# Zero rows stored from 98 partitions in place of 3, and the scaling of three layer norms on ScalarE in place of VectorE

## Chip, cores and metric

One core of a Trainium2 chip runs the whole program; nothing is sent between cores. The metric is the device time of one execution in microseconds. The kernel before took 5707.07 us (median of 3 runs, 5700.09 to 5714.35).

## What is computed

Two transformer blocks over 32 batches of 100 query rows and 1444 context rows, width 256, 16 heads. `x` is `(32, 100, 256)` and `ctx_2048` is `(32, 1444, 256)`, both float32. The reference, cut to its last lines:

```
x = x + _L0_xattn_ref(_layernorm(x), ctx_2048, ...)            # cross attention
x = x + _L0_ffn_ref(_layernorm(x), lut, gate_idx, up_idx, down_idx)
x = x + _L1_xattn_ref(_layernorm(x), ctx_2048, mask, ...)      # queries and output quantised to 8 bits
x = x + _L1_ffn_ref(_layernorm(x), Wr, br, w1, b1, w2, b2, ...) # 12 experts, top 3
_layernorm: (x - mean) / sqrt(var + 1e-5), over the 256 columns
```

The first three norms, called q0, ffn and q1 in the kernel, are those that the change touches. The fourth is done elsewhere. The expert stage gathers rows into slots of a DRAM buffer, `xd_dram`; slots that no row fills must hold zeros, so the buffer is filled with zeros beforehand.

## The kernel before

The first phase takes nearly all of the time (from 0 to about 4980 us of the trace). It walks over the batches in pairs of slots, A and B, of 48 steps each (`G`, the variable `g`). Slot A of iteration b computes the layer 0 attention of batch b; slot B the layer 1 attention of batch b-1. Beside its main attention each slot prepares the next: it builds the keys and values for the other layer ("side"), and runs a chain of small steps (norm, projection, feed-forward, quantising) of which each has a step number in the tables `PE_A`, `ACT_B`, `DVE_B` and so on. Every engine runs its own copy of this order, step by step, and is held by semaphores only. Nothing is reordered at run time: an instruction that waits holds all that is behind it on its engine.

In each step TensorE computes scores (L675), ScalarE their exponentials (`probs`, L1008), GpSimd the low part that bf16 leaves (`rest`, L1224), and TensorE the weighted values (L694, L696). Alongside, TensorE computes score maxima in units (L742) into two PSUM banks, and VectorE reduces each (L1375); TensorE may be two units ahead of VectorE. The side batch's keys are built in six chunks: TensorE L715, ScalarE L1024, VectorE L1403 into `k_parts`, and SyncE then copies them to `khat` with 18 DMAs (`load_khat`, L500). The first maxima unit of the side batch (step 17) waits for all of `khat` and `qhat` of that batch (L730, L731).

SyncE issues all of these DMAs on one queue in one order. At the end of slot A come two small DMAs (L508) and then `zero_rows` (L511 to L515), which stores 393 rows of 512 bf16 zeros out of `zeros3`, a tile with 3 partitions, each of which is the source of 131 rows. Slot B then issues: eight small DMAs of `load_qhat` (L484, L486), `x_q` (L550), the 1536 KB store `c_dram<-c_parts` (L466), `x_in` (L556), and the 18 DMAs of `khat` (L500), the first of each three after a wait for its chunk of `k_parts`.

The norm: VectorE takes mean and variance (L1429, L1434) and adds epsilon (L1437), GpSimd raises it to the power -0.5 (`power`, L1228), and VectorE writes `y = (x - mean) * rstd` over 100 x 256 float32 (`norm_apply`, L1439 to L1441). The norm's last step stands at step 3 of slot A (q0), and at steps 14 (ffn) and 32 (q1) of slot B. TensorE transposes `y` at step 6 of slot A and step 15 of slot B; for q1 VectorE quantises `y` from step 33 on.

Of the kernel before, what the change touches and what calls it, by code (L numbers as in the profile page):

```python
# [26 lines left out]
F32 = mybir.dt.float32  # L27
BF16 = mybir.dt.bfloat16
I32 = mybir.dt.int32
ALU = mybir.AluOpType  # L30
ACT = mybir.ActivationFunctionType
AX = mybir.AxisListType

B, S, D = 32, 100, 256
# [12 lines left out]
TW = 256  # L47
SUBS = TW // 128
CT = (TOPK * B * S + (TW - 1) * E) // TW
ZERO_ROWS = 3 * (-(-CT * TW // (3 * B)))  # L50
SLOT_ROWS = ZERO_ROWS * B
EPS_LN, EPS_Q = 1e-5, 1e-8
MAGIC = 1.5 * 2.0 ** 23
# [19 lines left out]
SPLIT_AT = [20, 25, 28, 28, 36, 36]  # L73
PE_A = {'q0T': 6, 'q0': 7, 'q0N': 10, 'o1T': 13, 'wo1': 14}
PE_B = {'oT': 7, 'wo': 11, 'y1T': 15, 'ffn0': 20, 'ffn1': 22, 'ffn2': 25, 'down': 29, 'q1T': 37, 'q1': 38, 'q1N': 44}
ACT_A = {'q0T': 7, 'q0N': 10, 'o1T': 13}
ACT_B = {'oT': 9, 'y1T': 15, 'ffn0': 21, 'ffn1': 23, 'ffn2': 26, 'q1T': 37, 'q1N': 44}
DVE_A = {'stats': 1,
 'var': 2,
 'apply': 3,  # L80
# [48 lines left out]
def exists(b):  # L129
    return not isinstance(b, int) or 0 <= b < B  # L130
# [48 lines left out]
def program(nc, a, out, ctx, sem, sems):  # L179
    def sb(stack, name, shape, dt):  # L180
        return stack.enter_context(nc.sbuf_tensor(name, shape, dt))
# [3 lines left out]
    xd_dram = nc.dram_tensor("xd_dram", (SLOT_ROWS, 2 * D), BF16, kind="Internal").ap()  # L185
# [6 lines left out]
    half_neg = sb(ctx, "half_neg", [128, 32], F32)  # L192
# [3 lines left out]
    p1 = ExitStack()  # L196
# [6 lines left out]
    qhat = [sb(p1, f"qhat{i}", [128, NP, 2, S], BF16) for i in range(2)]  # L203
    q_parts = [sb(p1, f"q_parts{i}", [128, 2, 2, S], BF16) for i in range(2)]
    zeros3 = sb(p1, "zeros3", [3, NP, S], BF16)
    probs = sb(p1, "probs", [128, 4, 432], F32)
    rest = sb(p1, "rest", [128, 4, 432], BF16)
    mask_sb = sb(p1, "mask_sb", [S, TP], F32)
# [25 lines left out]
    stats = sb(p1, "stats", [S, 6], F32)  # L234
    mv = sb(p1, "mv", [S, 2], F32)
    veps = sb(p1, "veps", [S, 1], F32)
    rstd = sb(p1, "rstd", [S, 1], F32)
    x_q = sb(p1, "x_q", [S, D], F32)
    x_res = sb(p1, "x_res", [S, D], F32)
    x2_in = sb(p1, "x2_in", [S, D], F32)  # L240
    x1 = sb(p1, "x1", [S, D], F32)
    x2 = sb(p1, "x2", [S, D], F32)
    x3 = sb(p1, "x3", [S, D], F32)
    rec = sb(p1, "rec", [S, NP, 2], F32)
    o_n = sb(p1, "o_n", [S, D], F32)
    y = sb(p1, "y", [S, D], F32)
# [93 lines left out]
    const_ready = sem("const_ready")  # L340
# [26 lines left out]
    mask_ready = sem("mask_ready")  # L367
    ln_var = {k: sem(f"ln_var_{k}") for k in ("q0", "ffn", "q1")}
    ln_rstd = {k: sem(f"ln_rstd_{k}") for k in ("q0", "ffn", "q1")}
    steps = ("oT", "wo", "y1T", "ffn0", "ffn1", "ffn2", "down", "q1T", "q1", "q1N",  # L370
             "o1T", "wo1", "q0T", "q0", "q0N")
    pe = {k: sem(f"pe_{k}") for k in steps}
    cp = {k: sem(f"cp_{k}") for k in steps}

    dv = {k: sem(f"dv_{k}") for k in ("y1", "h0", "h1", "h2", "x1", "x2", "q1i", "q1n", "q1lo", "o1i", "x3", "y0", "q0n", "q0lo")}

    lk = {k: sem(f"link_{k}") for k in ("post0", "post1", "qprep0")}

# [45 lines left out]
    def _(sp):  # L424
# [85 lines left out]

        def zero_rows(b):  # L511

            rows = xd_dram.rearrange("(b p r) d -> b p r d", b=B, p=3)[b]
            zero = zeros3[:, :, :].rearrange("p j q -> p (j q)")[:, 0:2 * D].rearrange("p (u c) -> p u c", u=1)
            sp.dma_start(rows, zero.to_broadcast([3, ZERO_ROWS // 3, 2 * D])).then_inc(out_sem, 16)  # L515

        def slot_a(b):
            side, post, prep = b - 1, b - 2, b + 1
# [476 lines left out]
    def _(ac):  # L995
# [61 lines left out]
        def copy_T(key, b, dst, src=None):  # L1057
            ac.wait_ge(pe[key], b + 1)
            nc.scalar.activation(dst[:, :, :].rearrange("p k q -> p (k q)"), (ch if src is None else src)[:, 0:2 * S],
                                 ACT.Copy).then_inc(cp[key], 1)  # L1060

        def q_high(l, key, b):
# [2 lines left out]
            nc.scalar.activation(q_parts[l][:, :, 0, :], ch[:, 0:2 * S].rearrange("p (s q) -> p s q", s=2),  # L1065
                                 ACT.Copy, scale=1.0 / HD ** 0.5).then_inc(cp[key], 1)

        def chain_a(b, g):
            post, prep = b - 2, b + 1
            if exists(post) and g == ACT_A["o1T"]:  # L1070
                copy_T("o1T", post, qT, chb)
            if exists(prep):
                if g == ACT_A["q0T"]:
                    copy_T("q0T", prep, yT)
                if g == ACT_A["q0N"]:
                    q_high(0, "q0N", prep)

        def chain_b(b, g):
            if not exists(b):
                return  # L1080
            if g == ACT_B["oT"]:
                copy_T("oT", b, yT)
            if g == ACT_B["y1T"]:
                copy_T("y1T", b, yT)
            for f in range(3):
                if g != ACT_B[f"ffn{f}"]:
                    continue
                ac.wait_ge(pe[f"ffn{f}"], b + 1)
                if f == 2:
                    ac.wait_ge(dv["h0"], b + 1)  # L1090
                else:
                    wait(ac, dv["h2" if f == 0 else "h1"], b)
                nc.scalar.activation(ex[f % 2][:, :, :], ch[:, 0:4 * S].rearrange("p (n m q) -> p n m q", n=2, m=2)[:, :, 0, :],
                                     ACT.Tanh, scale=0.5)
                nc.scalar.activation(gu[f % 2][:, :, :, :].rearrange("p n m q -> p (n m q)"), ch[:, 0:4 * S],
                                     ACT.Copy).then_inc(cp[f"ffn{f}"], 1)
            if g == ACT_B["q1T"]:
                copy_T("q1T", b, qT, chb)
            if g == ACT_B["q1N"]:
                q_high(1, "q1N", b)  # L1100
# [101 lines left out]
    def _(po):  # L1202
# [11 lines left out]
        po.memset(rest[:, :, 4 * S:432], 0.0).then_inc(const_ready, 1)  # L1214
        po.memset(mask_sb[:, :], 0.0).then_inc(const_ready, 1)
        po.memset(zeros3[:, :, :], 0.0).then_inc(const_ready, 1)
        po.memset(half_neg[:, :], -0.5).then_inc(const_ready, 1)
        po.wait_ge(w_split, 1)
        po.memset(khat[0][:, :, :], 1.0).then_inc(const_ready, 1)
# [5 lines left out]

        def power(key, b):
            po.wait_ge(ln_var[key], b + 1)
            po.tensor_tensor(rstd[:, :], veps[:, :], half_neg[0:S, 0:1], ALU.pow).then_inc(ln_rstd[key], 1)  # L1228

        def chain_a(b, g):  # L1230
            if exists(b + 1) and g == POOL_AT["q0"]:
# [82 lines left out]
    def _(ve):  # L1314
# [121 lines left out]
            ln.ready()  # L1436
            ve.tensor_scalar(veps[:, :], mv[:, 1:2], EPS_LN, None, ALU.add).then_inc(ln_var[key], 1)  # L1437

        def norm_apply(src, key, b):  # L1439
            ve.wait_ge(ln_rstd[key], b + 1)  # L1440
            return ve.tensor_scalar(y[:, :], src[:, :], mv[:, 0:1], rstd[:, 0:1], ALU.subtract, ALU.mult)  # L1441

        def quantise(ln, src, done, part):

# [18 lines left out]
        def chain_a(b, g):  # L1463
            post, prep = b - 2, b + 1
            if exists(prep):
                if g == DVE_A["stats"]:
                    state["prep"] = Link(ve, lk["qprep0"], 2, prep)
                    ve.wait_ge(x_q_in, 16 * (prep + 1))
                    norm_stats(state["prep"], x_q)
                if g == DVE_A["var"]:  # L1470
                    norm_var(state["prep"], "q0")
                    state["prep"].end()
                if g == DVE_A["apply"]:
                    norm_apply(x_q, "q0", prep).then_inc(dv["y0"], 1)
                if g == DVE_A["q_nat"]:
                    ve.wait_ge(pe["q0"], prep + 1)
                    ve.tensor_tensor(q_nat[:, :], ch[0:S, 0:D], bq_r[0][:, :], ALU.add).then_inc(dv["q0n"], 1)
                if g == DVE_A["q_low"]:
                    q_low(0, "q0N", prep, dv["q0lo"])
            if exists(post):  # L1480
                if g == DVE_A["n0"]:
                    state["post"] = Link(ve, lk["post1"], L_POST1, post)
                    normalise(state["post"], 1, post, 0)
                if g == DVE_A["n1"]:
                    normalise(state["post"], 1, post, 1)
                for i in range(3):
                    if g == DVE_A[f"k{i}"]:
                        if i == 0:
                            ve.wait_ge(o_norm[1], post + 1)
                        quantise(state["post"], o_n, dv["o1i"], i)  # L1490
                if g == DVE_A["wo1"]:
                    ve.wait_ge(pe["wo1"], post + 1)
                    state["post"](lambda: ve.scalar_tensor_tensor(t1[:, :], ch[0:S, 0:D], s_q[:, 0:1], sw_r[1][:, :],
                                                                  ALU.mult, ALU.mult))
                    state["post"](lambda: ve.tensor_tensor(t1[:, :], t1[:, :], bo_r[1][:, :], ALU.add))
                if g == DVE_A["x3"]:
                    state["post"].ready()
                    state["post"].end()
                    ve.wait_ge(x2_in_s, 16 * (post + 1))
                    wait(ve, x3_out, 16 * post)  # L1500
                    ve.tensor_tensor(x3[:, :], x2_in[:, :], t1[:, :], ALU.add).then_inc(dv["x3"], 1)

        def chain_b(b, g):
# [17 lines left out]
            if g == DVE_B["var"]:  # L1521
                norm_var(ln, "ffn")
            if g == DVE_B["apply"]:
                norm_apply(x1, "ffn", b).then_inc(dv["y1"], 1)
            for f in range(3):
                if g != DVE_B[f"h{f}"]:
                    continue
# [11 lines left out]
                norm_stats(ln, x2)  # L1539
                norm_var(ln, "q1")  # L1540
            if g == DVE_B["apply2"]:
                ln(lambda: norm_apply(x2, "q1", b))
            for i in range(3):
                if g == DVE_B[f"k{i}"]:
                    quantise(ln, y, dv["q1i"], i)
            if g == DVE_B["q_nat"]:
                ve.wait_ge(pe["q1"], b + 1)
# [12 lines left out]
                ve.wait_ge(flag_mm, B + 3)  # L1560
                ve.tensor_scalar(mask_flag[:, :], kv_bank[0][0:1, 0:1], 0.0, None, ALU.is_gt).then_inc(flag_ready, 1)

        L_POST0, L_POST1 = 27 - 9, 10

        def slot(main, side, chain, b):
            (ml, mb), (sl, sb_) = main, side
# [211 lines left out]
GROUPS = (HT + 1) // 2  # L1778
AT_LOGITS, AT_TOP, AT_SUMS, AT_PLACES = 6, 7, 8, 9
N_DMA = 21  # L1780
N_CONST = 12
N_SMALL = 8
N_CST = 7
N_PRO = 5
# [39 lines left out]
```

## Time and profile before

| | |
|---|---|
| median of 3 runs | 5707.07 us |
| profiled execution | 5720.73 us |
| its span (first to last instruction) | 5719.0 us |
| mean granted TensorE clock | 0.863 |
| busy PE / DVE / POOL / ACT | 76% / 65% / 55% / 43% |
| zero stores | 32, at 447.4 us to 4926.2 us |

PE is TensorE's matmuls, PEld its weight loads, DVE VectorE, ACT ScalarE, POOL GpSimd, SP SyncE and SPq the DMAs that it issues. The granted clock is 1.00 for 2.4 GHz and 0.50 for 1.2 GHz. A releaser is the instruction whose semaphore ended a wait; "issue" stands where the trace shows no such instruction. Durations of one instruction include the time in which it has begun and is held by a port.

### The profile page before, as it was taken

What the parts mean: (1) busy time and instruction counts of PE and PEld (TensorE: products, weight loads), DVE (VectorE), ACT (ScalarE), POOL (GpSimd) and SP (SyncE); (2) the same over time, 40 slices, a digit from 0 to 9 for tenths busy, and PEclk for the clock granted to TensorE, in tenths of its full rate; (3) what the DMA queues carried; (4) which work ended last, traced back from release to release, by engine and by line L of the source; (5) the groups of instructions that cost most, each with busy time, mean ns of one, the idle gap of its engine ahead of it and who ended that gap; (6) DMA issues with size and microseconds to landing.
All of it is one profiled execution on the core that took longest, in us unless ns stands there. A gap on an engine that the chain in (4) does not pass through costs nothing.

```text
span 5719.0 us, 120295 instructions
## 1 busy us (share of the span) xinstructions
PE 4339.5 (76%) x46609; PEld 3170.1 (55%) x46825; DVE 3730.8 (65%) x6726; ACT 2470.1 (43%) x5046; POOL 3149.2 (55%) x3413
## 2 busy tenths in 40 slices
PE   2368888888888888888888888888887888616993
PEld 1245556666666656566666666565565556314662
DVE  6956777777776777777777777767677776451113
ACT  0334444444444444444444444444444444322330
POOL 1415556565655655565566666555565656363225
PEclk8578989898888999998899899988899998657995
DMA  3253333333333333333333333334333332332223
GB/s 79 84 126 76 76 76 76 75 76 74 73 73 70 74 72 72 75 76 76 76 76 76 76 76 76 76 72 76 76 76 73 76 76 44 66 132 97 67 67 98
DMA packets 398393, 444.65 MB, mean 78 GB/s; under 512 B 102764, under 2 KB 373956, under 8 KB 393732
## 3 DMA queue, kind: packets, MB, share of 16 engines
q1 hardware_dynamic: 387108, 398.74, 33.3%
q10 hardware_dynamic: 3520, 18.48, 1.2%
q0 software_dynamic: 7200, 19.67, 1.0%
q8 instruction: 381, 6.24, 0.5%
q14 instruction: 184, 1.51, 0.1%
HBM read 178.96 MB, written 95.72 MB: 48 GB/s over the span
## 4 chain that ended last, share of the span: by engine, by line
PE 48%; DVE 26%; issue 11%; POOL 10%; ACT 2%; DMA 2%; SPq 1%; DVEq 0%; POOLq 0%; ACTq 0%
DVE mx L1375 9%; PE bank L742 9%; PE bank L720 8%; POOL rest L1224 7%; PE bank L675 6%; PE bank L715 5%; PE bank L694 4%; PE bank L947 3%; PE bank L810 3%; DVE y L1441 3%; PE bank L696 3%; PE bank L759 2%; PE bank L962 2%; DVE k_parts L1403 2%; POOL xd_dram L1290 1%
## 5 line engine op out<-in xcount | busy, mean ns | idle before, releaser
L1224 POOL TENSOR_TENSOR rest<-probs 128x400 bf16<-128x400 f32 x3072 | 2757.4, 917 | 1951.6 <-ACT probs L1008 1947.9
L1375 DVE TENSOR_REDUCE mx<-bank 100x1 f32<-100x482 f32 (+1 forms) x3072 | 1907.1, 651 | 940.9 <-PE bank L742 928.9
L1008 ACT ACTIVATE probs<-bank 128x400 f32<-128x400 f32 x3072 | 1516.8, 503 | 2091.6 <-PE bank L675 2050.7
L742 PE MATMUL bank<-khat,qhat 128*100 128x482 bf16 (+1 forms) x3072 | 1214.0, 421 | 817.9 <-DVE mx L1375 403.0
L694 PE MATMUL bank<-v_mem,probs 128*128 128x33 bf16 (+1 forms) x12288 | 1207.3, 183 | 69.1 <-POOL rest L1224 62.5
L696 PE MATMUL bank<-v_mem,rest 128*128 128x33 bf16 (+1 forms) x12288 | 1177.2, 179 | 0.0
L675 PE MATMUL bank<-qhat,khat 128*128 128x200 bf16 x6144 | 1126.4, 268 | 29.4 <-DMA qhat<-m_parts 19.7
L694 PEld LDWEIGHTS bank<-v_mem,probs 128*128 128x128 bf16 (+1 forms) x12288 | 971.1, 99 | 249.2 <-POOL rest L1224 126.8
L742 PEld LDWEIGHTS bank<-khat,qhat 128*100 128x100 bf16 x3072 | 362.0, 128 | 997.1 <-DVE mx L1375 564.1
L696 PEld LDWEIGHTS bank<-v_mem,rest 128*128 128x128 bf16 (+1 forms) x12288 | 875.6, 100 | 64.4 <-issue 0.5
L675 PEld LDWEIGHTS bank<-qhat,khat 128*128 128x128 bf16 x6144 | 586.2, 107 | 308.6 <-issue 74.2
L720 PE MATMUL bank<-wv,c_parts 128*128 128x256 bf16 x4608 | 701.1, 294 | 1.6 <-DVE v_mem L1407 1.4
L715 PE MATMUL bank<-c_parts,wk 128*128 128x512 bf16 x2088 | 589.3, 383 | 37.9 <-DVE c_parts L1413 11.3
L720 PEld LDWEIGHTS bank<-wv,c_parts 128*128 128x128 bf16 x4608 | 487.3, 108 | 115.4 <-issue 20.1
L1403 DVE SCALAR_TENSOR_TENSOR k_parts<-bank,bk,k_parts 128x512 bf16<-128x512 f32 x384 | 285.1, 743 | 135.3 <-ACT k_parts L1024 135.3
L1031 ACT ACTIVATE v_mem<-bank 128x512 bf16<-128x512 f32 x384 | 239.2, 623 | 155.5 <-PE bank L720 146.0
L715 PEld LDWEIGHTS bank<-c_parts,wk 128*128 128x128 bf16 x2304 | 216.9, 100 | 155.8 <-DVE k_parts L1403 15.0
L1024 ACT ACTIVATE k_parts<-bank,bk 128x512 bf16<-128x512 f32 x384 | 263.8, 687 | 81.5 <-PE bank L715 30.1
L1407 DVE TENSOR_TENSOR v_mem<-bank,v_mem 128x512 bf16<-128x512 f32 x384 | 262.7, 684 | 54.9 <-ACT v_mem L1031 54.8
L1295 POOL TENSOR_TENSOR arena<-arena 128x1280 bf16<-128x1280 f32 x49 | 113.7, 2320 | 289.3 <-ACT arena L1186 289.3
L1744 DVE TENSOR_TENSOR acc<-bank,arena 128x256 f32<-128x256 f32 x98 | 41.6, 424 | 307.5 <-ACT arena L1176 307.5
L1186 ACT ACTIVATE arena<-bank,b1a 128x256 f32<-128x256 f32 x245 | 104.3, 471 | 214.8 <-PE bank L947 213.7
(245 smaller groups left out, 4103.9 us busy)
## 6 DMA issues: line engine op xcount, KB each, us to landing
khat<-k_parts SPq DMA_DIRECT2D x1152, 128.0 KB, 6.4
c_dram<-c_parts SPq DMA_DIRECT2D x32, 1536.0 KB, 6.3
c_parts<-c_dram SPq DMA_DIRECT2D x96, 512.0 KB, 4.2
ctx_t<-in_ctxT SPq DMA_DIRECT2D x32, 1444.0 KB, 6.2
v_mem<-in_mask ACTq DMA_DIRECT2D x32, 564.1 KB
arena<-in_w SPq DMA_DIRECT2D x24, 640.0 KB, 5.5
xd_dram<-zeros SPq DMA_DIRECT2D x32, 393.0 KB
acc<-xd_dram SPq DMA_DIRECT2D x49, 256.0 KB, 2.8
```

The lines of the kernel that those rows point to most:

```text
L675: last = te.matmul(o, khat[l][:, j, (t + n) * 128:(t + n + 1) * 128], qhat[l][:, j, :, :].rearrange("p s q -> p (s q)"), start=not masked, ...
L694: te.matmul(o, pb[0:r, 2 * c + 1:2 * c + 256:2], v, start=(t + n == 0 and s == 0), stop=False, skip_group_check=True)
L696: last = te.matmul(o, rest[0:r, g % 4, c:c + 128], v, start=False, stop=(t + n == KT - 1), skip_group_check=True)
L715: last = te.matmul(kv_bank[i % 2][:, :], wk[l][:, pw, k, s * 128:s * 128 + 128], c_parts[:, pc, k, c * 512:c * 512 + 512], start=(n == 0), ...
L720: last = te.matmul(kv_bank[i % 2][:, half * D:(half + 1) * D], c_parts[:, pc, k, t * 128:t * 128 + 128], wv[l][:, pw, k, :], start=(n == 0 ...
L742: te.matmul(o, qhat[l][:, j, s, :], khat[l][:, j, c * MC:c * MC + n], start=not masked, stop=True).then_inc(m_mm[l], 1)
L1008: nc.scalar.activation(probs[:, g % 4, 0:4 * S], sc_bank[g % 2][:, 0:4 * S], ACT.Exp).then_inc(exp_done[l], 1)
L1024: nc.scalar.activation(k_parts[:, s, 0, c * 512:c * 512 + 512], kv_bank[i % 2][:, :], ACT.Identity, bias=bk[l][:, s:s + 1]).then_inc(kv_hi ...
L1224: po.tensor_tensor(rest[:, g % 4, 0:4 * S], probs[:, g % 4, 0:4 * S], hi, ALU.subtract).then_inc(res_done[l], 1)
L1375: ve.tensor_reduce(mx3[:, h, s * 4 + jj, c:c + 1], mx_bank[u % 2][0:S, 0:min(MC, T - c * MC)], AX.X, ALU.max).then_inc(m_red[l], 1)
L1403: ve.scalar_tensor_tensor(k_parts[:, s, 1, c * 512:c * 512 + 512], kv_bank[i % 2][:, :], bk[l][:, s:s + 1], k_parts[:, s, 0, c * 512:c * 5 ...
L1407: ve.tensor_tensor(vhat[l][:, t:t + 2, :, HD:2 * HD], kv_bank[i % 2][:, :].rearrange("p (n h d) -> p n h d", n=2, h=H), vhat[l][:, t:t + 2 ...
```

## The change

The zero store takes its source from a new tile of 98 partitions, `zero_row`, and each partition is the source of 4 rows of the same size (392 rows in place of 393). For each of the three norms VectorE no longer writes `y`. It computes one column, `shift = -mean * rstd`, and ScalarE writes `y` as `Identity(rstd * x + shift)`. `rstd` and `shift` have a column for each norm. ScalarE's step stands at step 4 of slot A and at steps 14 and 32 of slot B. VectorE waits for `y` of q1 ahead of its first quantising step.

```diff
-ZERO_ROWS = 3 * (-(-CT * TW // (3 * B)))
+ZERO_ROWS = CT * TW // B
-ACT_A = {'q0T': 7, 'q0N': 10, 'o1T': 13}
-ACT_B = {'oT': 9, 'y1T': 15, ...}
+ACT_A = {'y0': 4, 'q0T': 7, 'q0N': 10, 'o1T': 13}
+ACT_B = {'oT': 9, 'y1': 14, 'y1T': 15, 'ffn0': 21, 'ffn1': 23, 'ffn2': 26, 'y2': 32, 'q1T': 37, 'q1N': 44}
+    zero_row = sb(p1, "zero_row", [ZERO_ROWS // 4, 2 * D], BF16)
-    rstd = sb(p1, "rstd", [S, 1], F32)
+    rstd = sb(p1, "rstd", [S, 3], F32)
+    shift = sb(p1, "shift", [S, 3], F32)
         def zero_rows(b):
-            rows = xd_dram.rearrange("(b p r) d -> b p r d", b=B, p=3)[b]
-            zero = zeros3[:, :, :].rearrange("p j q -> p (j q)")[:, 0:2 * D].rearrange("p (u c) -> p u c", u=1)
-            sp.dma_start(rows, zero.to_broadcast([3, ZERO_ROWS // 3, 2 * D])).then_inc(out_sem, 16)
+            rows = xd_dram.rearrange("(b p r) d -> b p r d", b=B, r=4)[b]
+            zero = zero_row[:, :].rearrange("p (u c) -> p u c", u=1)
+            sp.dma_start(rows, zero.to_broadcast([ZERO_ROWS // 4, 4, 2 * D])).then_inc(out_sem, 16)
+        def normed(key, src, b, done):                                  # ScalarE
+            ac.wait_ge(ln_shift[key], b + 1)
+            nc.scalar.activation(y[:, :], src[:, :], ACT.Identity, scale=rstd[:, ln_col[key]],
+                                 bias=shift[:, ln_col[key]]).then_inc(done, 1)
+            if exists(prep) and g == ACT_A["y0"]:
+                normed("q0", x_q, prep, dv["y0"])
+            if g == ACT_B["y1"]:
+                normed("ffn", x1, b, dv["y1"])
+            if g == ACT_B["y2"]:
+                normed("q1", x2, b, dv["y2"])
+        po.memset(zero_row[:, :], 0.0).then_inc(const_ready, 1)
-        def norm_apply(src, key, b):
+        def norm_shift(key, b):                                         # VectorE
             ve.wait_ge(ln_rstd[key], b + 1)
-            return ve.tensor_scalar(y[:, :], src[:, :], mv[:, 0:1], rstd[:, 0:1], ALU.subtract, ALU.mult)
+            ve.scalar_tensor_tensor(shift[:, ln_col[key]], mv[:, 0:1], -1.0, rstd[:, ln_col[key]],
+                                    ALU.mult, ALU.mult).then_inc(ln_shift[key], 1)
             for i in range(3):
                 if g == DVE_B[f"k{i}"]:
+                    if i == 0:
+                        ve.wait_ge(dv["y2"], b + 1)
                     quantise(ln, y, dv["q1i"], i)
```

## Rows read from the trace of the kernel before

**Rows 1.** The page: busy time of each engine, and granted clock in 40 slices.

```profile
PE 4339.5 (76%) x46609; PEld 3170.1 (55%) x46825; DVE 3730.8 (65%) x6726; ACT 2470.1 (43%) x5046; POOL 3149.2 (55%) x3413
PEclk8578989898888999998899899988899998657995
```

**Rows 2.** Waits: who waited for whom, us in total, times, longest.

```profile
PE bank L742 <- DVE mx L1375: 403.0, 536, 6.7
PE bank L742 <- issue: 398.5, 62, 13.7
```

**Rows 3.** Chain that ended last, 2100 to 2400 us: start us, us, what.

```profile
2218.61 2.90 DVE y L1441
2221.50 0.58 DVE mx L1375
2222.53 0.66 PE bank L720 x6
...
2225.00 11.23 issue
2236.23 1.01 PE bank L742 x2
2237.24 1.28 PE bank L720 x6
...
2307.74 2.44 issue
...
2371.74 11.26 issue
```

**Rows 4.** Timeline of SyncE, 2160 to 2300 us: start, us (of all merged), what, count.

```profile
2195.31 0.72 SPq L515 DMA_DIRECT2D xd_dram<-zeros  x1
2196.13 12.14 SPq L484 DMA_DIRECT2D qhat<-q_parts  x3
...
2214.94 0.37 SPq L466 DMA_DIRECT2D c_dram<-c_parts  x1
...
2215.85 13.92 SPq L500 DMA_DIRECT2D khat<-k_parts  x18
...
2280.65 1.92 SPq L484 DMA_DIRECT2D qhat<-q_parts  x3
...
2286.13 0.42 SPq L460 DMA_DIRECT2D ctx_t<-in_ctxT  x1
```

**Rows 5.** Stretches: us, busy of each engine, granted clock, DMA share, GB/s.

```profile
2197.00:2211.00 14.00, 12.36 (x120) 7.67 (x122) 10.04 (x17) 7.90 (x15) 7.62 (x9) 1.00 0.19 32
...
2216.00:2220.00 4.00, 3.12 (x30) 1.96 (x28) 3.97 (x8) 1.37 (x3) 2.45 (x4) 1.00 1.03 390
2220.00:2235.00 15.00, 2.87 (x36) 2.45 (x36) 5.03 (x9) 1.85 (x4) 3.06 (x4) 0.78 1.06 164
...
2236.00:2242.00 6.00, 5.77 (x39) 4.03 (x40) 2.48 (x5) 1.63 (x3) 1.08 (x2) 0.50 0.11 13
```

**Rows 6.** Zero stores: ns min/median/max of the issue, first and last start.

```profile
L515 SPq DMA_DIRECT2D xd_dram<-zeros x32: 712/717/727, 447.4 to 4926.2; - x32
```

**Rows 7.** Timeline of VectorE, 2200.7 to 2214 us: the last chunk of keys.

```profile
2213.00 0.75 DVE L1403 SCALAR_TENSOR_TENSOR k_parts<-bank,bk,k_parts 128x512 bf16<-128x512 f32 x1 [1.30 <-ACT k_parts L1024]
```

**Rows 8.** Stretch with one store of 100 rows out of 100 partitions (`x_dram`).

```profile
2167.40:2167.90 0.50, 0.50 (x7) 0.45 (x5) 0.50 (x3) 0.33 (x1) 0.50 (x1) 1.00 0.60 172
```

**Rows 9.** The norm's last step: ns min/median/max, first and last start.

```profile
L1441 DVE TENSOR_SCALAR y<-x,mv,rstd x64: 412/2264/4915, 323.0 to 4857.3; 100x256 f32<-100x256 f32 x64
L1441 DVE TENSOR_SCALAR y<-x_q,mv,rstd x32: 404/944/944, 53.6 to 4618.1; 100x256 f32<-100x256 f32 x32
```

**Rows 10.** Timeline, 2255 to 2290 us: VectorE at q1's norm, then GpSimd.

```profile
2262.95 1.55 DVE L1441 TENSOR_SCALAR y<-x,mv,rstd 100x256 f32<-100x256 f32 x1
...
2262.68 1.66 POOL L1224 TENSOR_TENSOR rest<-probs 128x400 bf16<-128x400 f32 x2
```

**Rows 11.** Timeline of GpSimd, 2217.3 to 2222 us, at ffn's norm.

```profile
2218.07 3.28 POOL L1224 TENSOR_TENSOR rest<-probs 128x400 bf16<-128x400 f32 x4
```

**Rows 12.** A VectorE operation on 8 columns with two SBUF inputs: ns min/median/max.

```profile
L1389 DVE TENSOR_TENSOR m_nat<-m_nat x128: 166/169/779, 145.0 to 4943.7; 100x8 f32<-100x8 f32 x128
```

**Rows 13.** ScalarE by form: busy us, mean ns; idle before, releaser.

```profile
L1186 ACT ACTIVATE arena<-bank,b1a 128x256 f32<-128x256 f32 x245 | 104.3, 471 | 214.8 <-PE bank L947 213.7 <-issue 0.5
...
L1176 ACT ACTIVATE arena<-bank 128x256 f32<-128x256 f32 x98 | 37.5, 383 | 128.8 <-PE bank L966 128.8
```

More of the change, by code:

```diff
@@ L75 @@
 PE_B = {'oT': 7, 'wo': 11, 'y1T': 15, 'ffn0': 20, 'ffn1': 22, 'ffn2': 25, 'down': 29, 'q1T': 37, 'q1': 38, 'q1N': 44}
-ACT_A = {'q0T': 7, 'q0N': 10, 'o1T': 13}
-ACT_B = {'oT': 9, 'y1T': 15, 'ffn0': 21, 'ffn1': 23, 'ffn2': 26, 'q1T': 37, 'q1N': 44}
+ACT_A = {'y0': 4, 'q0T': 7, 'q0N': 10, 'o1T': 13}
+ACT_B = {'oT': 9, 'y1': 14, 'y1T': 15, 'ffn0': 21, 'ffn1': 23, 'ffn2': 26, 'y2': 32, 'q1T': 37, 'q1N': 44}
 DVE_A = {'stats': 1,
@@ L369, in program @@
     ln_rstd = {k: sem(f"ln_rstd_{k}") for k in ("q0", "ffn", "q1")}
+    ln_shift = {k: sem(f"ln_shift_{k}") for k in ("q0", "ffn", "q1")}
+    ln_col = {k: slice(i, i + 1) for i, k in enumerate(("q0", "ffn", "q1"))}
     steps = ("oT", "wo", "y1T", "ffn0", "ffn1", "ffn2", "down", "q1T", "q1", "q1N",
@@ L373, in program @@
     cp = {k: sem(f"cp_{k}") for k in steps}
-    dv = {k: sem(f"dv_{k}") for k in ("y1", "h0", "h1", "h2", "x1", "x2", "q1i", "q1n", "q1lo", "o1i", "x3", "y0", "q0n", "q0lo")}
+    dv = {k: sem(f"dv_{k}") for k in ("y1", "h0", "h1", "h2", "x1", "x2", "q1i", "q1n", "q1lo", "o1i", "x3", "y0", "y2", "q0n", "q0lo")}
     lk = {k: sem(f"link_{k}") for k in ("post0", "post1", "qprep0")}
@@ L1227, in power @@
             po.wait_ge(ln_var[key], b + 1)
-            po.tensor_tensor(rstd[:, :], veps[:, :], half_neg[0:S, 0:1], ALU.pow).then_inc(ln_rstd[key], 1)
+            po.tensor_tensor(rstd[:, ln_col[key]], veps[:, :], half_neg[0:S, 0:1], ALU.pow).then_inc(ln_rstd[key], 1)
         def chain_a(b, g):
@@ L1473, in chain_a @@
                 if g == DVE_A["apply"]:
-                    norm_apply(x_q, "q0", prep).then_inc(dv["y0"], 1)
+                    norm_shift("q0", prep)
                 if g == DVE_A["q_nat"]:
@@ L1523, in chain_b @@
             if g == DVE_B["apply"]:
-                norm_apply(x1, "ffn", b).then_inc(dv["y1"], 1)
+                norm_shift("ffn", b)
             for f in range(3):
@@ L1541, in chain_b @@
             if g == DVE_B["apply2"]:
-                ln(lambda: norm_apply(x2, "q1", b))
+                norm_shift("q1", b)
             for i in range(3):
                 if g == DVE_B[f"k{i}"]:
+                    if i == 0:
+                        ve.wait_ge(dv["y2"], b + 1)
                     quantise(ln, y, dv["q1i"], i)
@@ L1561, in chain_b @@
                 ve.tensor_scalar(mask_flag[:, :], kv_bank[0][0:1, 0:1], 0.0, None, ALU.is_gt).then_inc(flag_ready, 1)
-        L_POST0, L_POST1 = 27 - 9, 10
+        L_POST0, L_POST1 = 17, 10
         def slot(main, side, chain, b):
@@ L1780 @@
 N_DMA = 21
-N_CONST = 12
+N_CONST = 13
 N_SMALL = 8
```

## The prediction

> **What bounds the kernel now.** I read the page first. TensorE is the busiest engine, at 76%, and its granted clock is below full in nearly every slice [rows 1]. So TensorE is close to the bound but has gaps, and the question is who makes them. The list of waits answers for the largest: TensorE stood before the maxima matmul L742 for 403.0 us because VectorE had not yet reduced a bank, and for 398.5 us, in 62 pieces, for "issue", which means that no instruction in the trace ended the wait [rows 2]. The chain in order of time shows both in one period. The norm's last step holds the chain for 2.90 us, and shortly after TensorE stands for 11.23 us ahead of L742; the same comes back 147 us later (11.26 us), and a short one of 2.44 us lies in the other slot [rows 3]. With two pieces for each batch, 31 short ones of about 2.4 us leave (398.5 - 74)/31 = 10.5 us for each long one.
>
> In the code a wait ahead of the first maxima unit of the side batch is for `khat`, so this "issue" is a DMA landing. The timeline of SyncE says why it lands late. The zero store is issued at 2195.31. The eight small DMAs behind it start at 2196.13, and the next large one, `c_dram`, only at 2214.94. In slot A, where no zero store goes before them, the same eight take from 2280.65 to 2286.13, 5.5 us [rows 4]. While they hang, the DMA share is 0.19, which is 3 of 16 engines at work, at 32 GB/s [rows 5]. At that rate the 402 KB of zero rows take 12.6 us at least, and they are through when the issues run at their normal pace again, at most 17 us after the store: 131 rows for each of three engines, 0.10 to 0.13 us a row. Meanwhile SyncE can't hand further work to full queues. From 2216 to 2235 the DMA share is 1.03 and 1.06: the transfers of `c_dram` and `khat` are then bound by the DMA engines themselves [rows 5].
>
> **The zero store.** The source has 98 partitions with 4 rows each. How many engines take it no row shows. Bounds: the 100-partition store ran at share 0.60, some ten engines [rows 8], the 3-partition one at 3. I take ten to sixteen, near the first: 39 to 25 rows for each, at 0.13 us 5.1 to 3.3 us, which is over when the eight small DMAs behind it are issued (5.5 us). The eight then take 5.5 us as in slot A, 2196.1 to 2201.6, `x_q` follows with 0.5 us, and `c_dram` is issued at 2202.1 in place of 2214.94, 12.8 us sooner. By the Trainium skill ("DMA: Bandwidth & Descriptors", section "Why a DMA increments its semaphore by 16 and not by 1") a transfer uses the largest number up to 16 that divides the slowest dimension of both sides: 3 for 3, 10 for 100, and 14 for 98. The shares 0.19 and 0.60 agree with its first two figures; no row here shows the third.
>
> From the issue of `c_dram` to TensorE's resumption at 2236.23 it took 21.3 us, all of it with the engines full. The same work gives 2202.1 + 21.3 = 2223.4. Two other things could be later. The last chunk of keys is ready at 2213.75 [rows 7]; its three DMAs, 13.92/18 = 0.77 us each [rows 4], are out by 2216.1, so the full engines stay the limit. TensorE itself reaches the first side unit at 2225.00, or 2.3 us sooner with the cheaper norm (below): 2222.7. So the stall shrinks from 11.2 to about 0.7 us, and TensorE goes on 12.8 us sooner. In a batch whose stall is the mean 10.5, TensorE's own arrival is the limit, 10.5 + 2.3 = 12.8 less at most a microsecond. I take 12.4 us for each batch, for norm and stall together.
>
> **The clock.** Behind the stall the clock stands at 0.50 for at least 6 us of busy TensorE [rows 5]: six matmuls L720 advance the chain by 1.28 us in place of 0.66 [rows 3]. The engine had been idle before the clock fell. Without the idle time those 6 us of work take 3; some of the stretch waits for others, so I take 2.5 us. Ends: 0 and 3 us.
>
> **The norm on VectorE.** Unheld, the step takes 0.41 us; as a rule it takes 0.94 (q0), about 1.5 (q1) and about 3 us (ffn, median of both 2.26) [rows 9]. It ends when GpSimd pauses: at ffn, four residuals run back to back from 2218.07 to 2221.35 [rows 11] and the step from 2218.5 to 2221.5; at q1 two residuals end at 2264.34 and the step at 2264.50 [rows 10]. The `shift` that replaces it has one column but two SBUF inputs. The nearest row, L1389, takes 0.17 us when free and 0.78 at most [rows 12]: it is held too, but only for one residual. So I take 0.45 us at ffn (end of the residual under way, 2218.9), and bound it by 0.17 and 3. Saved at ffn: 2.5 us on VectorE, of which TensorE waits 2.3. These are the 2.3 us counted above.
>
> The held durations of rows 9, not the unheld one, are what ScalarE relieves VectorE of. The Trainium skill ("ScalarE: Activation LUTs", section "Rules for kernel authors") speaks against the move: additions and multiplications belong on VectorE. With the step unheld at 0.41 us that would be right here, a loss of 0.15 us for each norm against ScalarE's time below, some 14 us in all; held, the trace contradicts it.
>
> **The norm on ScalarE.** An activation of 256 columns takes 383 ns without and 471 ns with a bias column [rows 13]; scale adds a second column: 383 + 2 x 88 = 559 ns, ends 0.47 and 0.65. ScalarE is 43% busy [rows 1], so three of these, 1.7 us a batch, are covered. What is new is its wait for `shift`: the exponentials of the next step are queued behind it, and TensorE's scores two steps on wait for these. At ffn the exponential behind is late by 0.9 us (norm done 2219.5), while GpSimd still has older residuals in hand until 2220.5: no cost. If the cover were gone, the 0.9 us would be paid. At q1 `shift` ends at about 2263.55, ScalarE is done at 2264.15, and the VectorE step that now waits for it starts 0.3 us sooner than behind the old norm (2264.50). Saved: 0.3 us, ends -1 and +1. At q0 anything saved is given back: TensorE waits 2.44 us for the other `khat` in that slot [rows 3], and nothing here makes that land sooner. The memset of `zero_row`, once, lies beside the wait for weights: nothing.
>
> **Sum.** 12.4 + 2.5 + 0.3 = 15.2 us a batch. The zero stores come every (4926.2 - 447.4)/31 = 144.5 us [rows 6], and 30 of them are followed by such a stall (the first iterations have no zero store, the last no further keys). 30 x 15.2 = 456 us. The profiled execution took 5720.7 us, so 5264.7; it lay 13.7 us above the median of the runs, which gives 5251. I predict 5250 us.
>
> **Rivals.**
> 1. *Fewer engines (slower).* If 98 partitions went to 2 engines, each would have 196 rows, 25.5 us at 0.13 in place of 17. Then `khat` lands 8.5 us later, the stall is near 19 us and hides the ffn gain: 30 x (8.5 - 0.3) = +246, 5953 us. It decides as soon as one engine gets more than the present 131 rows. Against it speaks the 100-partition store at share 0.60 [rows 8]. 3%.
> 2. *The zero store isn't what holds `khat`.* Then only 0.3 us a batch is left, as the ffn gain falls into the stall: 5698 us, no change. Against it: 5.5 us for the same eight DMAs in slot A [rows 4]. 3%.
> 3. *Part of the delay stays*, with 7 engines (56 rows, 7.3 us) or queues that still fill: the stall keeps some 2.5 us, 30 x 12.7 saved, 5326 us. 6%.
> 4. *ScalarE's waits cost.* `shift` is starved as the old step was (up to 3 us), the exponentials stand behind it, and TensorE loses the 2.3 us of ffn and 1 us at q1: 30 x 3.1 = 93 less, 5344 us. For it: rows 11 show no pause in four residuals. Against: 0.78 us at most in rows 12. 13%.
> 5. *The second low-clock stretch goes as well.* Around q1's norm TensorE has short waits behind VectorE too. If the clock stays at 1.00 there, about 10 us of half clock end, 5 us a batch more: 5100 us. 15%.
>
> The forecast keeps 60%. The range runs from rival 5 to a little over rival 4, where the bounds of clock (+75 us if nothing comes back) end as well: 5110 to 5370. Faster by over 0.3% (17 us, about what a measurement of this kernel can tell from no change): 94%; within it 3%; slower 3%.
>
> **What would show it.** In the profile after: the eight small DMAs behind the zero store in about 5.5 us; a DMA share of 0.6 or more for a few us in place of 0.19 for 14 us; L742's wait for "issue" down from 398.5 to about 100 us; 30 zero stores' distance at about 129 us; clock 1.00 where it was 0.50 behind the stall; a new L1441-like line of VectorE below 0.8 us and an activation of about 0.56 us. The prediction is wrong if `khat` still lands after TensorE's arrival by more than 2 us, if the clock falls all the same with TensorE busy, or if waits of ScalarE for `shift` turn up ahead of L1008 and pass on to TensorE.

## The result, and the profile after

The changed kernel takes 5263.44 us (median of 4 runs, 5248.15 to 5273.29), against 5703.58 us before: a ratio of 0.923, 95% interval 0.920 to 0.926. The forecast was 5250 us, range 5110 to 5370.

The page of the kernel after, beside rows 1; the slices of granted clock are mostly 9 where they were 8 and 9.

```profile
PE 4257.9 (81%) x46825; PEld 3110.9 (59%) x46825; DVE 3661.9 (70%) x6726; ACT 2505.6 (48%) x5142; POOL 3159.0 (60%) x3414
PEclk8569999999999999999999999999999998559995
```

Its list of waits, beside rows 2 (the maxima matmul is now L746):

```profile
ACT y L1075 <- DVE shift L1458: 208.7, 65, 7.0
...
PE bank L746 <- DVE mx L1392: 356.7, 530, 6.7
...
PE bank L746 <- issue: 80.0, 43, 13.4
```

TensorE's wait for a transfer fell from 398.5 to 80.0 us, its wait for VectorE from 403.0 to 356.7. A new wait of ScalarE for `shift` has come, 208.7 us in all. The timeline of SyncE, beside rows 4:

```profile
2137.44 0.89 SPq L519 DMA_DIRECT2D xd_dram<-zero_row  x1
2138.43 2.07 SPq L488 DMA_DIRECT2D qhat<-q_parts  x3
...
2144.59 0.82 SPq L470 DMA_DIRECT2D c_dram<-c_parts  x1
...
2145.91 13.47 SPq L504 DMA_DIRECT2D khat<-k_parts  x18
```

From the zero store to `c_dram` SyncE now needs 7.2 us; before it was 19.6. The eight small DMAs take 5.7 us (2138.43 to 2144.11). Stretches of the kernel after, beside rows 5: right behind the zero store, and TensorE where it had run at half clock.

```profile
2006.40:2008.20 1.80, 1.80 (x25) 1.21 (x22) 1.23 (x3) 1.01 (x2) 1.21 (x2) 1.00 0.88 249
```

```profile
2175.00:2181.00 6.00, 6.00 (x76) 5.49 (x74) 3.73 (x6) 2.90 (x7) 3.55 (x4) 1.00 0.35 91
```

A share of 0.88 is 14 of 16 engines, the 14 for 98 partitions that no row before the change could show, and the clock stands at 1.00 behind the place where TensorE had stood. The chain in order of time, 2137 to 2270 us, beside rows 3:

```profile
2160.72 1.95 DVE shift L1458
2162.67 0.58 DVE mx L1392
...
2163.70 0.66 PE bank L724 x6
...
2166.17 0.63 issue
...
2167.38 0.66 PE bank L724 x6
...
2234.61 1.89 issue
```

Where 11.23 us stood, 0.63 are left, and six matmuls behind it advance the chain by 0.66 us in place of 1.28. In their place in the chain stands `shift`, which I had put at 0.45 us. Its durations, and those of ScalarE's `y`, beside rows 9:

```profile
L1458 DVE SCALAR_TENSOR_TENSOR shift<-mv,rstd x96: 148/806/2040, 52.8 to 4405.0; 100x1 f32<-100x1 f32 x96
```

```profile
L1075 ACT ACTIVATE y<-x,shift,rstd x64: 585/600/601, 329.8 to 4405.8; 100x256 f32<-100x256 f32 x64
```

The distance of two zero stores (rows 6) is the period:

```profile
L519 SPq DMA_DIRECT2D xd_dram<-zero_row x32: 888/893/902, 444.1 to 4472.2; - x32
```

### The profile page after: what moved, and what is told of

It is laid out like the page before. It is cut to its first block, busy times and chain, and to the rows that moved or that the text cites. A ratio compares the mean times of both kernels' runs of the same rounds, so it can differ in the third digit from the quotient of the medians.

```text
span 5262.2 us, 120608 instructions
## 1 busy us (share of the span) xinstructions
PE 4257.9 (81%) x46825; PEld 3110.9 (59%) x46825; DVE 3661.9 (70%) x6726; ACT 2505.6 (48%) x5142; POOL 3159.0 (60%) x3414
## 4 chain that ended last, share of the span: by engine, by line
PE 53%; DVE 25%; POOL 10%; issue 5%; ACT 3%; DMA 3%; SPq 1%; POOLq 0%; DVEq 0%; ACTq 0%
PE bank L746 9%; DVE mx L1392 9%; PE bank L724 8%; POOL rest L1241 7%; PE bank L679 7%; PE bank L698 5%; PE bank L719 5%; PE bank L951 3%; PE bank L814 3%; PE bank L700 3%; PE bank L763 3%; PE bank L966 2%; DVE k_parts L1420 2%; DVE shift L1458 2%; POOL xd_dram L1307 2%
## 5 line engine op out<-in xcount | busy, mean ns | idle before, releaser
L746 PE MATMUL bank<-khat,qhat 128*100 128x482 bf16 (+1 forms) x3072 | 1191.5, 413 | 452.2 <-DVE mx L1392 356.7
L679 PE MATMUL bank<-qhat,khat 128*128 128x200 bf16 x6144 | 1109.1, 265 | 38.3 <-DMA qhat<-m_parts 19.6
L679 PEld LDWEIGHTS bank<-qhat,khat 128*128 128x128 bf16 x6144 | 574.4, 106 | 320.0 <-issue 70.0
L746 PEld LDWEIGHTS bank<-khat,qhat 128*100 128x100 bf16 x3072 | 358.3, 127 | 631.9 <-DVE mx L1392 518.4
L719 PE MATMUL bank<-c_parts,wk 128*128 128x512 bf16 x2304 | 627.8, 383 | 22.5 <-DVE k_parts L1420 11.4
L724 PE MATMUL bank<-wv,c_parts 128*128 128x256 bf16 x4608 | 641.9, 277 | 2.0 <-DVE v_mem L1424 1.9
L724 PEld LDWEIGHTS bank<-wv,c_parts 128*128 128x128 bf16 x4608 | 457.3, 101 | 85.7 <-issue 3.0
```

The source lines that it names most:

```text
L679: last = te.matmul(o, khat[l][:, j, (t + n) * 128:(t + n + 1) * 128], qhat[l][:, j, :, :].rearrange("p s q -> p (s q)"), start=not masked, ...
L719: last = te.matmul(kv_bank[i % 2][:, :], wk[l][:, pw, k, s * 128:s * 128 + 128], c_parts[:, pc, k, c * 512:c * 512 + 512], start=(n == 0), ...
L724: last = te.matmul(kv_bank[i % 2][:, half * D:(half + 1) * D], c_parts[:, pc, k, t * 128:t * 128 + 128], wv[l][:, pw, k, :], start=(n == 0 ...
L746: te.matmul(o, qhat[l][:, j, s, :], khat[l][:, j, c * MC:c * MC + n], start=not masked, stop=True).then_inc(m_mm[l], 1)
```

## The experiments

My theory: the store from 3 partitions filled the queues of three DMA engines, SyncE could not hand over what stood behind it, and `khat` landed 11 us after TensorE wanted it. (The traces show SyncE held and the transfers late; that full queues are what holds it is my reading of them.) The norm brings its part only where that wait is gone. The main rivals: the norm carries the gain; or the store costs wherever it stands.

**Each part alone.** The first kernel is the one before with the new store only (the edit is cut to its last lines).

```diff
...
-            rows = xd_dram.rearrange("(b p r) d -> b p r d", b=B, p=3)[b]
-            zero = zeros3[:, :, :].rearrange("p j q -> p (j q)")[:, 0:2 * D].rearrange("p (u c) -> p u c", u=1)
-            sp.dma_start(rows, zero.to_broadcast([3, ZERO_ROWS // 3, 2 * D])).then_inc(out_sem, 16)
+            rows = xd_dram.rearrange("(b p r) d -> b p r d", b=B, r=4)[b]
+            zero = zero_row[:, :].rearrange("p (u c) -> p u c", u=1)
+            sp.dma_start(rows, zero.to_broadcast([ZERO_ROWS // 4, 4, 2 * D])).then_inc(out_sem, 16)
```

> The kernel before with the new zero store alone (98 partitions), norms as before. Queue theory (three engines' full queues held SyncE back and khat landed late): the eight small DMAs behind the store take about 5.5 us, c_dram is issued 12.8 us sooner, TensorE's wait of 10.5 us ahead of the side batch's first maxima unit goes, and 2.5 us of half clock with it: 30 x 13.0 = 390 us less, about 5315 us. Rival (the norm carries the gain, the store was hidden anyway): about 5700 us.

It took 5335.97 us, ratio 0.932 (0.929 to 0.936). Its waits:

```profile
PE bank L743 <- DVE mx L1377: 402.5, 541, 6.7
...
PE bank L743 <- issue: 80.1, 35, 13.6
```

The wait for "issue" is what it is with the whole change, the wait for VectorE what it was before. The store brings 374 of the 440 us. The page gives TensorE's busy time, which was 4339.5 us before:

```profile
PE 4285.4 (80%) x46825; PEld 3130.3 (59%) x46825; DVE 3727.0 (70%) x6726; ACT 2468.9 (46%) x5046; POOL 3145.7 (59%) x3414
```

The second is the kernel after with the old store (393 rows out of `zeros3` again; cut to the last lines).

```diff
...
-            rows = xd_dram.rearrange("(b p r) d -> b p r d", b=B, r=4)[b]
-            zero = zero_row[:, :].rearrange("p (u c) -> p u c", u=1)
-            sp.dma_start(rows, zero.to_broadcast([ZERO_ROWS // 4, 4, 2 * D])).then_inc(out_sem, 16)
+            rows = xd_dram.rearrange("(b p r) d -> b p r d", b=B, p=3)[b]
+            zero = zeros3[:, :, :].rearrange("p j q -> p (j q)")[:, 0:2 * D].rearrange("p (u c) -> p u c", u=1)
+            sp.dma_start(rows, zero.to_broadcast([3, ZERO_ROWS // 3, 2 * D])).then_inc(out_sem, 16)
```

> The kernel after with the old zero store (3 partitions, 393 rows). Queue theory: the 1 to 2.3 us that the norm frees at ffn fall into the wait for khat, which stays at about 11 to 13 us; only q1's 0.3 us a batch is left: about 5695 us. Rival (the two parts add up): the norm alone brings what the store alone leaves of the whole, some 55 us: about 5650 us.

It took 5712.05 us, ratio 1.0005 (0.9989 to 1.0021): nothing. Its waits show where the gain went:

```profile
PE bank L745 <- issue: 451.1, 62, 14.9
PE bank L745 <- DVE mx L1390: 358.0, 534, 6.7
```

TensorE waits 45 us less for VectorE and 53 us more for the transfer. Its page has TensorE's busy time:

```profile
PE 4331.9 (76%) x46825; PEld 3149.6 (55%) x46825; DVE 3665.1 (64%) x6726; ACT 2505.0 (44%) x5142; POOL 3158.7 (55%) x3413
```

The norm alone brings 0, behind the new store it brings 5336 - 5263 = 73 us: the two parts don't add, one uncovers the other. The 73 is the least certain figure here. The four runs of the store alone are spread over 47 us, and the two ratios to the kernel before, 0.932 and 0.923, are only some 55 us apart.

**The same store in another place.** The kernel before, with its 3 partitions, but the store goes between the second and third `c_parts` load.

```diff
-                zero_rows(side)
...
+                if c == 1:
+                    zero_rows(b)
```

> The kernel before with its 3-partition zero store, issued between the second and the third c_parts load in place of the end of slot A. Queue theory: what counts is who is queued behind the store; there nothing is urgent for some 14 us, so the stall goes as with the store alone: about 5315 us. Rival (the store from 3 partitions costs wherever it stands, by memory bandwidth or by SyncE): 5700 us, or a new stall behind its new place, 5450 to 5700 us.

It took 5332.21 us, ratio 0.934 (0.932 to 0.937), as the new store does. The timeline of SyncE in it:

```profile
1946.65 0.75 SPq L517 DMA_DIRECT2D xd_dram<-zeros  x1
1960.28 0.54 SPq L474 DMA_DIRECT2D c_parts<-c_dram  x1
```

```profile
PE bank L743 <- issue: 66.6, 31, 13.6
```

Behind the store SyncE has nothing to issue for 13 us. The slow store is as slow as ever (25 GB/s at a DMA share of 0.16 from 1954.6 to 1958.6), and costs nothing that can be measured: TensorE's wait for the transfer is gone as well. So what cost 374 us was who stood behind it.

**How many partitions.** The kernel after with the 392 zero rows out of 2, 7 and 49 partitions.

```diff
-            rows = xd_dram.rearrange("(b p r) d -> b p r d", b=B, r=4)[b]
-            zero = zero_row[:, :].rearrange("p (u c) -> p u c", u=1)
-            sp.dma_start(rows, zero.to_broadcast([ZERO_ROWS // 4, 4, 2 * D])).then_inc(out_sem, 16)
+            rows = xd_dram.rearrange("(b p r) d -> b p r d", b=B, p=P)[b]      # P = 2, 7, 49
+            zero = zero_row[0:P, :].rearrange("p (u c) -> p u c", u=1)
+            sp.dma_start(rows, zero.to_broadcast([P, ZERO_ROWS // P, 2 * D])).then_inc(out_sem, 16)
```

> The kernel after, the same 392 zero rows out of 2 partitions, 196 rows each. Engine theory (a store runs on a number of engines that divides both sides' leading counts): 2 engines, DMA share 0.125, 196 rows x 0.125 us = 24.5 us; SyncE is held 8 us longer than with 3 partitions, khat lands 8 us later: stall near 21 us, 30 x 8 = 240 us above the kernel before: about 5940 us. Rival (only the change from 3 partitions to many counts, not the rows per engine): about 5700 us.

> The kernel after, the 392 zero rows out of 7 partitions, 56 rows each. Engine theory: 7 engines, DMA share 0.44 while the store runs, 56 x 0.125 = 7 us, of which 5.5 are covered by the small DMAs: c_dram 0 to 2 us later than with 98 partitions, TensorE arrives 1 us after or before khat: 5263 to 5320 us. Partition theory (each source partition is read at its own rate): the same for 7.

> The kernel after, the 392 zero rows out of 49 partitions, 8 rows each. Engine theory: 7 divides 49 and 392, so 7 engines with 56 rows each, as with 7 partitions: same DMA share of about 0.44 and the same time within 0.3%. Partition theory (the rows of one partition are the limit): 8 rows each, over in 1 us, so faster drained than with 7 partitions and like 98.

| partitions | rows per engine | from the store to `c_dram`, us | wait for "issue", us | time, us | ratio to before (interval) |
|---|---|---|---|---|---|
| 2 | 196 (2 engines) | 19.1 | 433.7 | 5694.17 | 0.998 (0.996 to 0.999) |
| 7 | 56 (7) | 13.2 | 249.1 | 5525.69 | 0.968 (0.966 to 0.971) |
| 49 | 56 (7) | 8.2 | 93.0 | 5282.95 | 0.926 (0.924 to 0.929) |

With 98 partitions the row would be 7.2, 80.0 and 5263.44, with 3 (the norm-only kernel) 19.6, 451.1 and 5712.05: the longer SyncE is held, the longer TensorE waits. But rows per engine don't order these, and two of my forecasts missed: 5940 for 2 partitions, 5263 to 5320 for 7. Two partitions are no slower than three, though each engine has half as many rows again; and 7 and 49 partitions, with 56 rows per engine each, lie 243 us apart: 49 are close to 98, as the second theory had it. The same view for each, a stretch while the zero store runs (clock, DMA share and GB/s at the end of the line); first 2, then 7, then 49 partitions:

```profile
2192.20:2206.00 13.80, 12.16 (x119) 7.60 (x121) 10.00 (x17) 7.76 (x15) 7.58 (x9) 1.00 0.16 33
```

```profile
2114.10:2119.00 4.90, 4.84 (x51) 3.00 (x48) 2.66 (x5) 3.07 (x7) 2.76 (x4) 1.00 0.42 61
```

```profile
2021.10:2023.60 2.50, 2.44 (x29) 1.69 (x30) 1.22 (x2) 1.37 (x3) 1.62 (x2) 1.00 0.48 143
```

The DMA share near 0.45 says that 7 engines work with 7 and with 49 partitions: the number of engines is as expected. But they move 61 GB/s from 7 neighbouring partitions and 143 from 49. From 2 it is 33 GB/s at share 0.16, from 3 it was 32 at 0.19 [rows 5]. The small DMAs are in these rates; where a microsecond has none of them, the store runs at 25 GB/s from 2 and from 3 partitions and at 50 from 7. So something on the side of the source limits the rate, the same for 2 and 3 partitions and about twice as much for 7. SyncE is held accordingly in the kernel with 7 (with 98 partitions the first line is 2.07):

```profile
2113.41 8.24 SPq L488 DMA_DIRECT2D qhat<-q_parts  x3
...
2125.72 0.37 SPq L470 DMA_DIRECT2D c_dram<-c_parts  x1
```

I had counted 5.5 us of a store as covered by the eight small DMAs. Only about 2 us are: the first three last as long as the store drains (8.24 us; 401 KB at 50 GB/s take 8.0), and the last five take their usual pace behind them. Here `c_dram` goes out 13.2 us behind the store in place of 7.2.

**The same seven, apart.** Whether it is the partition or a path that neighbours share:

```diff
-            zero = zero_row[0:7, :].rearrange("p (u c) -> p u c", u=1)
+            zero = zero_row[0:49:7, :].rearrange("p (u c) -> p u c", u=1)
```

It took 5346.82 us, ratio 0.937 (0.934 to 0.941): 179 us faster than seven neighbours, but above the 5310 that I had allowed. Two stretches, early and late in the store:

```profile
2052.82:2055.32 2.50, 2.37 (x28) 1.69 (x30) 1.32 (x3) 1.23 (x3) 1.49 (x3) 1.00 0.46 141
...
2055.82:2057.82 2.00, 2.00 (x15) 1.13 (x14) 1.25 (x2) 1.32 (x3) 0.71 (x1) 1.00 0.24 48
```

At first seven engines move 141 GB/s, as from 49 partitions; then a slow tail follows. The limit belongs to a path that neighbours share, not to a partition. The Trainium skill ("SBUF — State Buffer", section "Door 1: The DMA port swizzle") says that four neighbouring partitions lie on one DMA port, and that a partition and the one 32 further share it as well, and gives 27.2 GB/s for each port as the rate that large transfers approach. The trace agrees for the neighbours: one port for 2 and 3 partitions (33 and 32 GB/s, with some other traffic in it), two for 7 (61). Of the seven apart, 0 and 35 would share a port by that page; the tail fits this, but no run here tells that pair from any other cause.

**Shift with one tensor input.**

```diff
-            ve.scalar_tensor_tensor(shift[:, ln_col[key]], mv[:, 0:1], -1.0, rstd[:, ln_col[key]],
-                                    ALU.mult, ALU.mult).then_inc(ln_shift[key], 1)
+            ve.tensor_scalar(shift[:, ln_col[key]], mv[:, 0:1], rstd[:, ln_col[key]], -1.0,
+                             ALU.mult, ALU.mult).then_inc(ln_shift[key], 1)
```

> The kernel after with shift computed as a tensor_scalar: mean as its only tensor input, rstd as a pointer scalar, -1 as a constant. Theory (shift takes 2.04 us at ffn because its second tensor input needs the read port that GpSimd's residuals hold): shift takes about 0.15 to 0.2 us in all three places, ScalarE's y comes 1.9 us sooner at ffn, TensorE's 1.40 us wait there shrinks to about 0.3: 1.1 to 1.9 us a batch, 5210 to 5230 us. Rival (the pointer scalar is held too, or the time is given back in the next wait): shift keeps 2.04 us, or the time stays at 5263 us.

The instruction does what was expected, and the time doesn't move, as the rival had it: 5264.27 us, ratio 0.921 (0.919 to 0.923), against 5263.44 for the kernel after.

```profile
L1458 DVE TENSOR_SCALAR shift<-mv,rstd x96: 202/205/215, 52.9 to 4405.3; 100x1 f32<-100x1 f32 x96
```

```profile
PE bank L746 <- DVE mx L1392: 330.9, 504, 6.7
...
PE bank L746 <- issue: 98.5, 58, 13.5
```

`shift` is never held now. TensorE's wait for VectorE falls by 26 us, and its wait for `khat` rises by 18: it arrives sooner than the transfer. The rest, 9 us, is TensorE's busy time (4266.7 against 4257.9).

**GpSimd's power two steps later**, on top of the one-input shift.

```diff
-POOL_AT = {'q0': 3, 'ffn': 11, 'q1': 31}
+POOL_AT = {'q0': 3, 'ffn': 13, 'q1': 31}
```

> As e4 (shift with one tensor input), and GpSimd raises ffn's variance at step 13 in place of 11, the step at which VectorE has it ready. Theory (at step 11 GpSimd stands 2.2 us for the variance and then works off a row of residuals, which is what held the norm): GpSimd's wait for veps at ffn goes, the row of back-to-back residuals breaks up, VectorE may wait up to 1 us for rstd: 5200 to 5230 us, at most 15 us from e4. Rival (GpSimd at step 13 is behind VectorE by more than 1 us): VectorE waits for rstd and the time rises to 5260 us or more.

It took 5260.90 us, ratio 0.921 (0.917 to 0.924), no difference that can be measured, where 5200 to 5230 had been expected. GpSimd's wait for the variance fell from 168.7 to 113.1 us over the run, but TensorE's waits did not fall (330.2 us for VectorE, 108.2 for the transfer). The rival's reason did not come either: VectorE waits 9.6 us for `rstd`, as with the step at 11 (9.5).

**The transfers ahead of khat.** With the one-input shift, the zero store in the place of the moved-store kernel, and slot A's context load behind the `khat` loads:

```diff
-            if exists(prep):
-                load_ctx(prep)
             if exists(side):
                 sp.wait_ge(flag_ready, 1)
...
                 load_khat(1, side)
+            if exists(prep):
+                load_ctx(prep)
...
-                zero_rows(side)
...
+                if c == 1:
+                    zero_rows(b)
```

> The kernel of the one-input shift with two changes of SyncE's order: the zero store (98 partitions) stands between the second and third c_parts load, and the load of the next context (1.5 MB) behind slot A's khat loads in place of ahead of them. Theory (the faster norm's gain is given back because TensorE now arrives before khat in both slots, and khat is held by the DMAs ahead of it): khat lands 1 us sooner in slot B and 4 us or more sooner in slot A, the waits for issue ahead of the first side unit go from about 80 us in all to under 30 us, 2 to 4 us a batch: 5140 to 5205 us. Rival (the context then lands after step 20, where ScalarE splits it, and ScalarE waits there): a new wait of ScalarE for ctx_t, 5260 us or slower.

It took 5212.32 us (5199.92 to 5220.88), ratio 0.912 (0.909 to 0.914), the fastest kernel here, though 7 us outside of what I expected.

```profile
PE bank L747 <- DVE mx L1393: 330.0, 503, 6.7
...
PE bank L747 <- issue: 62.3, 41, 11.9
```

The wait for the transfer fell by 36 us (98.5 to 62.3), about half of what was expected (under 30 us left). The rival's price did not come: ScalarE waits 1.0 us in all for the context. Two more kernels take the three edits apart. The first puts the two-input shift back, the second the zero store:

```diff
-            ve.tensor_scalar(shift[:, ln_col[key]], mv[:, 0:1], rstd[:, ln_col[key]], -1.0,
-                             ALU.mult, ALU.mult).then_inc(ln_shift[key], 1)
+            ve.scalar_tensor_tensor(shift[:, ln_col[key]], mv[:, 0:1], -1.0, rstd[:, ln_col[key]],
+                                    ALU.mult, ALU.mult).then_inc(ln_shift[key], 1)
```

> Both changes of SyncE's order, with the two-input shift of the kernel after. Theory (the freed time of the one-input shift had been given back only because TensorE then stood before khat): with khat early, the 1.40 us wait at ffn comes back and isn't covered, 30 x 1.4 = 42 us slower than with the one-input shift: 5245 to 5260 us. Rival (the order alone brings the 51 us, shift has no part in it even now): 5212 us within 10.

```diff
-                if c == 1:
-                    zero_rows(b)
...
+                zero_rows(side)
```

> One-input shift and the context load behind slot A's khat, but the zero store (98 partitions) back at the end of slot A. Theory: the wait of slot A is gone, that of slot B (TensorE arrives about 1 us before khat) is back in part: 0.5 to 1 us a batch slower than with both, 5225 to 5245 us. Rival (only the zero store's place counted in the 51 us): 5263 us.

They took 5240.75 us (5238.06 to 5245.08) and 5244.25 us (5229.38 to 5249.18), 28 and 32 us above the kernel with all three; the first lies a little below its expected 5245. So the one-input shift, worth nothing where TensorE then stood for `khat`, is worth 28 us once `khat` is early, less than the 42 expected; TensorE's wait for VectorE is 27 us longer without it (357.1 against 330.0). The zero store's place is worth 32 us, and the later context load 20 (5264.27 to 5244.25).

## Why the prediction was right, and where not

*The stall.* Held. The wait for "issue" fell by 318 us, 10.6 for each of 30 batches, against 10.5 less 0.7 forecast; `c_dram` left 12.4 us sooner relative to the store (19.6 to 7.2), forecast 12.8. The place experiment shows that the order of the queue was the cause.

*The clock.* Held, near its size. The clock stands at 1.00 where it was 0.50, and the L724 groups take 0.66 us. What it gave back can be read from TensorE's busy time, since the work is the same. From the norm-only kernel to the kernel after, which differ in the store alone, it falls from 4331.9 to 4257.9 us, 74 us or 2.5 a batch, and the wait for "issue" by 371; together 445 of the 448 us between their profiled executions. From the kernel before to the one with the store alone it falls by 54, 1.8 a batch, against 2.5 forecast. (In the trace before 216 matmul records are missing, so the real figure is a little larger.)

*The sum.* The period went from 144.5 to (4472.2 - 444.1)/31 = 129.9 us, 14.5 less; forecast 15.2.

*The norm, in total.* 73 us behind the new store, where I had counted (2.3 + 0.3) x 30 = 78 less what the transfer gives back. The total fits in part by luck: 46 us are TensorE's shorter wait for VectorE (402.5 to 356.7), and 27 are busy time of TensorE (4285.4 to 4257.9), which I had not counted for the norm and which need not come from it. Executions of one kernel differ by as much: the four of the store alone lie between 5300 us at a mean granted clock of 0.895 and 5347 at 0.885. Of the wait for VectorE I had expected up to 78.

*The term of `shift` at ffn* was mis-sized. I took 0.45 us, "it is held too, but only for one residual". It took 2.04 us. The timeline of GpSimd in the kernel after:

```profile
2160.18 2.48 POOL L1241 TENSOR_TENSOR rest<-probs 128x400 bf16<-128x400 f32 x3
```

It held through three residuals without a pause and ended with the last, at 2162.66. Before it had been four; now ScalarE, which waits for `shift`, feeds no fourth. So the first half of rival 4 came true at ffn: `shift` was starved and the exponentials stood behind it. ScalarE waited 208.7 us in all; 139.4 of them are there even with the one-input `shift`, so the hold accounts for 69. This passed on to TensorE in part, which the prediction had named as a sign of being wrong: TensorE's wait for VectorE fell by 46 us, 1.5 a batch, in place of the 2.3 + 0.3 forecast, and its wait for `probs` (L679) is 14.3 us where it was 5.1 (L675). With the one-input `shift` the two are 330.9 and 6.4: the wait for VectorE is then 72 us below the 403.0 of before, close to the 78. The full price of rival 4, 93 us, did not come (its own terms, 2.3 and 1 us, give 99). At q1 (0.60 us) and q0 (0.81) it was held for one residual as forecast. ScalarE's `y` took 0.60 us, forecast 0.56.

*The drain of the store* was mis-sized as well, and so were the prices of rivals 1 and 3. I had taken 0.13 us for each row of an engine, whatever its source, and 5.5 us of cover. From 98 partitions a store is faster than that (share 0.88, 249 GB/s, so 401 KB in 1.6 us at that rate). From 2 partitions the whole store takes what it takes from 3, so each engine gets through 196 rows in the time of 131: with 196 rows for each of 2 engines it is 5694 us and not 5953. With 7 engines it is 5283 or 5526 us by where the partitions lie, and not 5326. (98 partitions on 2 or on 7 engines were not run.) That the forecast didn't feel this is luck: by my rate 28 rows take 3.6 us, which is within the 5.5 us of cover that I had counted but not within the 2 us that there are. The store was over in time because it drains faster than I thought.

*Rival 5* did not come. A second stretch of low clock is still there around q1's norm: before, the clock is 0.50 from 2270 to 2278 us, after, from 2200 to 2204. The range was also drawn a little short of it, from 5110 where this rival gives 5100.

## What to carry to other kernels

A wait that ends in "issue" ahead of a matmul is worth following to the DMA queue: look for a transfer with a low DMA share that holds the issuing engine, and first ask whether it can stand where nothing urgent is behind it; that was worth as much as making it fast. In these runs a store out of a few neighbouring partitions was slow whatever the number of engines. A faster step that ends ahead of a transfer is worth nothing until the transfer is early too, so edits have to be tried together before one is dropped.

## What I had not expected of the hardware

- The read rate of this store depends on where its source partitions lie: 61 GB/s from 7 neighbours, but at first 141 from 7 that lie 7 apart, with the same 7 engines; 33 from 2 neighbours.
- A VectorE operation on a single column with two SBUF tensor inputs can be held for 2.04 us by back-to-back GpSimd operations; the same arithmetic with one tensor input and a pointer scalar took 0.202 to 0.215 us in all 96 places.
- SyncE's next DMAs are held for most of the time in which the slow store drains: three small ones took 12.14 us behind 3 partitions, 8.24 behind 7 neighbours and 2.07 behind 98. So small DMAs behind it give little cover.
